# First routing of a two-layer token router: loops written out, and each engine's step takes groups at different stages

### What is the reference?

```
def _L0_ffn_ref(x, Wg, W1, W2):
    ...
    router_logits = jnp.einsum('bsd,de->bse', x, Wg)
    top_logits, top_idx = jax.lax.top_k(router_logits, TOP_K)
    top_w = jax.nn.softmax(top_logits, axis=-1)
    combine = jnp.sum(jax.nn.one_hot(top_idx, E, dtype=x.dtype) * top_w[..., None], axis=-2)
    ...
    for e in range(E):
        h = jax.nn.silu(xt @ W1[e]) @ W2[e]
        out = out + cw[:, e:e + 1] * h
...
x = x + _L0_conv_ref(_ln_c(x), L0_conv_codebook, L0_conv_bias)
t = _to_tokens(x)
t = t + _L0_ffn_ref(_ln_t(t), L0_ffn_Wg, L0_ffn_W1, L0_ffn_W2)
x = _from_tokens(t, x)
x = x + _L1_conv_ref(_ln_c(x), L1_conv_bias, L1_conv_up_filter, L1_conv_down_filter)
t = _to_tokens(x)
t = t + _L1_ffn_ref(_ln_t(t), L1_ffn_router_w, L1_ffn_w1, L1_ffn_w2, L1_ffn_w3)
```

### Which lines change?

In the first routing the loops of all engines are written out over 26 steps. In each step an engine handles several groups: VectorE places group n-6, picks for n-5, normalises n-3 and measures n-2; TensorE ranks n-5, makes logits of n-4 and turns n-3; ScalarE takes the exponent of n-5, copies n-3 and takes the root of n-2. Group 0 goes ahead of the others by two steps and has them to itself. The normalisation's mean and root have a ring of two buffers, and a semaphore of their own behind the reciprocal. The factor products and the splits of factors and weights move from the end to steps 14 to 17. GpSimd's scatters and SyncE's loads keep their order.

```diff
--- before.py
+++ after.py
-NORM_STEPS, PICK_STEPS, PLACE_STEPS = 3, 5, 4
+NORM_STEPS, PICK_STEPS, PLACE_STEPS = 2, 5, 4
...
-    def __init__(self, nc, ctx, sem, name, eps):
+    def __init__(self, nc, ctx, sem, name, eps, ring=1):
         sb = lambda n, s: ctx.enter_context(nc.sbuf_tensor(f"{name}_{n}", s, F32))
-        self.nc, self.eps = nc, eps
-        self.stats, self.mv = sb("stats", [P, IG, 6]), sb("mv", [P, IG, 2])
-        self.rstd, self.shift = sb("rstd", [P, IG]), sb("shift", [P, IG])
-        self.chain, self.beat = sem(f"{name}_chain"), sem(f"{name}_beat")
+        self.nc, self.eps, self.ring = nc, eps, ring
+        self.stats, self.mv = sb("stats", [P, IG, 6]), sb("mv", [P, ring, IG, 2])
+        self.rstd, self.shift = sb("rstd", [P, ring, IG]), sb("shift", [P, IG])
+        self.chain, self.beat, self.inverted = sem(f"{name}_chain"), sem(f"{name}_beat"), sem(f"{name}_inverted")
         self.var_ready, self.std_ready, self.shifted, self.act_beat, self.applied = (sem(f"{name}_{n}") for n in ("var", "std", "shift", "act_beat", "applied"))
 
 
+def norm_slot(m, g):
+
+    return g % m.ring if m.ring > 1 else 0
+
+
...
 def norm_scale(m, dve, ig, q):
 
     nc, px, g = m.nc, pixels(q), QT * ig + q
-    ch = Chain(dve, m.chain, NORM_STEPS * g + 2)
+    i = norm_slot(m, g)
     need(dve, m.std_ready, g + 1)
-    ch.after(nc.vector.reciprocal(m.rstd[0:px], m.rstd[0:px]))
+    nc.vector.reciprocal(m.rstd[0:px, i], m.rstd[0:px, i]).then_inc(m.inverted, 1)
+    need(dve, m.inverted, g + 1)
...
@@ -838,7 +845,7 @@
 
     with ExitStack() as ctx:
         sem = ctx.enter_context(stage_semaphores(nc, "r0_"))
-        ro = Router(nc, ctx, sem, r, 0, xs)
+        ro = Router(nc, ctx, sem, r, 0, xs, norm_ring=2)
         fa, fb = (ctx.enter_context(nc.sbuf_tensor(n, [P, N_UP * PPX], F32)) for n in ("factor_a", "factor_b"))
         down_b = ctx.enter_context(nc.sbuf_tensor("down_b", [P, N_DOWN * TPX], F32))
         x_in = [sem(f"x_in{q}") for q in range(QT)]
@@ -849,7 +856,14 @@
                           c0_x[0:CP, ig * SIDE * IG:(ig + 1) * SIDE * IG, :].rearrange("p n c -> p (n c)")).then_inc(x_out[ig], 16)
 
         block = ctx.enter_context(nc.Block())
-        LAST = (IMAGE_GROUPS - 1, QT - 1)
+        APPLY, LOGITS, PICK, PLACE, FIRST = 1, 2, 3, 4, 2
+        STEPS, WEIGHTS_AT = GROUPS + PLACE + FIRST, 14
+
+        def lagged(n, lag):
+
+            if n == lag:
+                return [(0, 0)]
+            return [divmod(n - lag - FIRST, QT)] if 1 <= n - lag - FIRST < GROUPS else []
 
         @block.sync
         def _(sp):
@@ -884,65 +898,65 @@
             for ig in range(1, IMAGE_GROUPS):
                 store_x(act, ig)
 
-            def step(ig, q):
-                last = before(ig, q)
-                norm_root(ro.norm, act, ig, q)
-                if last:
-                    route_exponent(ro, act, *last)
-                route_copy_rows(ro, act, ig, q)
-                route_copy_turned(ro, act, ig, q)
-            groups(act, step)
-            route_exponent(ro, act, *LAST)
-
-            act.wait_ge(w_in, 32)
-            nc.scalar.activation(wt.w1h[:], wt.w1f, ACT.Copy).then_inc(w_split, 1)
-            act.wait_ge(g_ready, 1)
-            nc.scalar.activation(r.gh[:], fa[:], ACT.Copy).then_inc(gh_ready, 1)
+            for n in range(STEPS):
+                for ig, q in lagged(n, PICK):
+                    route_exponent(ro, act, ig, q)
+                for ig, q in lagged(n, APPLY):
+                    route_copy_rows(ro, act, ig, q)
+                    route_copy_turned(ro, act, ig, q)
+                for ig, q in lagged(n, 0):
+                    norm_root(ro.norm, act, ig, q)
+                if n == WEIGHTS_AT:
+                    act.wait_ge(w_in, 32)
+                    nc.scalar.activation(wt.w1h[:], wt.w1f, ACT.Copy).then_inc(w_split, 1)
+                if n == WEIGHTS_AT + 2:
+                    act.wait_ge(g_ready, 1)
+                    nc.scalar.activation(r.gh[:], fa[:], ACT.Copy).then_inc(gh_ready, 1)
 
         @block.gpsimd
         def _(pool):
             route_clear(ro, pool)
-            groups(pool, lambda ig, q: route_scatter(ro, pool, ig, q))
+            for n in range(GROUPS):
+                route_scatter(ro, pool, *divmod(n, QT))
             route_finish(ro, pool)
 
         @block.tensor
         def _(pe):
 
-            def step(ig, q):
-                last = before(ig, q)
-                if last:
-                    route_ranks(ro, pe, *last)
-                route_turn(ro, pe, ig, q)
-                route_logits(ro, pe, ig, q)
-            groups(pe, step)
-            route_ranks(ro, pe, *LAST)
+            for n in range(STEPS):
+                for ig, q in lagged(n, PICK):
+                    route_ranks(ro, pe, ig, q)
+                for ig, q in lagged(n, LOGITS):
+                    route_logits(ro, pe, ig, q)
+                for ig, q in lagged(n, APPLY):
+                    route_turn(ro, pe, ig, q)
             route_count_all(ro, pe)
 
         @block.vector
         def _(dve):
 
-            def step(ig, q):
-                last = before(ig, q)
-                need(dve, x_in[q], 16 * CGS * (ig + 1), ro.norm.beat)
-                norm_measure(ro.norm, dve, ig, q, r.x[0:pixels(q), bass.ds(QT * ig + q, 1)].rearrange("p a t c -> p (a t) c"))
-                if last:
-                    route_pick(ro, dve, *last)
-                norm_scale(ro.norm, dve, ig, q)
-                route_normalise(ro, dve, ig, q)
-                if last:
-                    route_place(ro, dve, *last)
-            groups(dve, step)
-            route_pick(ro, dve, *LAST)
-
-            dve.wait_ge(factors_in, 64)
-            nc.vector.scalar_tensor_tensor(fa[:], fa[:], 4.0, fb[:], ALU.mult, ALU.mult).then_inc(g_ready, 1)
-            route_place(ro, dve, *LAST)
+            for n in range(STEPS):
+                for ig, q in lagged(n, PLACE):
+                    route_place(ro, dve, ig, q)
+                for ig, q in lagged(n, PICK):
+                    route_pick(ro, dve, ig, q)
+                for ig, q in lagged(n, APPLY):
+                    norm_scale(ro.norm, dve, ig, q)
+                    route_normalise(ro, dve, ig, q)
+                for ig, q in lagged(n, 0):
+                    need(dve, x_in[q], 16 * CGS * (ig + 1), ro.norm.beat)
+                    norm_measure(ro.norm, dve, ig, q, r.x[0:pixels(q), QT * ig + q])
+                if n == WEIGHTS_AT + 1:
+                    dve.wait_ge(factors_in, 64)
+                    nc.vector.scalar_tensor_tensor(fa[:], fa[:], 4.0, fb[:], ALU.mult, ALU.mult).then_inc(g_ready, 1)
+                    nc.vector.tensor_tensor(r.down[:], r.down[:], down_b[:], ALU.mult)
+                if n == WEIGHTS_AT + 2:
+                    dve.wait_ge(w_split, 1)
+                    nc.vector.tensor_tensor(wt.w1l[:], wt.w1f, wt.w1h[:].bitcast(F32), ALU.subtract)
+                if n == WEIGHTS_AT + 3:
+                    dve.wait_ge(gh_ready, 1)
+                    nc.vector.tensor_tensor(r.gl[:], fa[:], r.gh[:].bitcast(F32), ALU.subtract)
             route_make_table(ro, dve)
-            nc.vector.tensor_tensor(r.down[:], r.down[:], down_b[:], ALU.mult)
-            dve.wait_ge(gh_ready, 1)
-            nc.vector.tensor_tensor(r.gl[:], fa[:], r.gh[:].bitcast(F32), ALU.subtract)
-            dve.wait_ge(w_split, 1)
-            nc.vector.tensor_tensor(wt.w1l[:], wt.w1f, wt.w1h[:].bitcast(F32), ALU.subtract)
 
 
 class Experts:
```

More of the change, by code:

```diff
@@ L421, in norm_measure @@
     for t in range(IG):
-        ins = nc.vector.bn_aggr(m.mv[0:px, t, :], m.stats[0:px, t, :])
+        ins = nc.vector.bn_aggr(m.mv[0:px, i, t, :], m.stats[0:px, t, :])
     ch.after(ins)
-    nc.vector.tensor_scalar(m.rstd[0:px], m.mv[0:px, :, 1], m.eps, None, ALU.add).then_inc(m.var_ready, 1)
+    nc.vector.tensor_scalar(m.rstd[0:px, i], m.mv[0:px, i, :, 1], m.eps, None, ALU.add).then_inc(m.var_ready, 1)
 def norm_root(m, act, ig, q):
-    px = pixels(q)
+    px, i = pixels(q), norm_slot(m, QT * ig + q)
     need(act, m.var_ready, QT * ig + q + 1)
-    m.nc.scalar.activation(m.rstd[0:px], m.rstd[0:px], ACT.Sqrt).then_inc(m.std_ready, 1)
+    m.nc.scalar.activation(m.rstd[0:px, i], m.rstd[0:px, i], ACT.Sqrt).then_inc(m.std_ready, 1)
 def norm_scale(m, dve, ig, q):
     nc, px, g = m.nc, pixels(q), QT * ig + q
-    ch = Chain(dve, m.chain, NORM_STEPS * g + 2)
+    i = norm_slot(m, g)
     need(dve, m.std_ready, g + 1)
-    ch.after(nc.vector.reciprocal(m.rstd[0:px], m.rstd[0:px]))
+    nc.vector.reciprocal(m.rstd[0:px, i], m.rstd[0:px, i]).then_inc(m.inverted, 1)
+    need(dve, m.inverted, g + 1)
 def norm_apply(m, dve, ig, q, out, x):
-    px = pixels(q)
+    px, i = pixels(q), norm_slot(m, QT * ig + q)
     for t in range(IG):
-        ins = m.nc.vector.tensor_scalar(out[:, t, :], x[:, t, :], m.mv[0:px, t, 0:1], m.rstd[0:px, t:t + 1],
```

(13 more changed lines are left out.)

### What did one profiled run look like?

One profiled execution on the slowest core, in us unless ns is written; L12 is line 12 of the kernel. 1 busy time (PEld: TensorE's weight loads), 2 busy tenths in 40 slices (PEclk: granted clock), 3 DMA queues, 4 the chain that ended last, 5 costly groups with the idle time before them and its releaser, 6 DMA issues. The chain is left out here.

```text
span 1537.8 us, 30157 instructions
## 1 busy us (share of the span) xinstructions
PE 1115.6 (73%) x6195; PEld 881.0 (57%) x6196; DVE 976.8 (64%) x3803; ACT 645.5 (42%) x1295; POOL 732.2 (48%) x703
## 2 busy tenths in 40 slices
PE   0599133330099999999559989789797699999930
PEld 0599033330099999999435555455464577777720
DVE  6766266656066666666474867677765688787844
ACT  2465144441044444444333655545646244444410
POOL 0332177778434444444460464574545655555520
PEclk9999555555599999999779999999898699999965
DMA  9232685411122222222340021121101232222259
GB/s 223 63 107 63 148 259 90 79 48 51 38 68 62 62 62 61 63 62 62 94 140 1 22 71 36 51 56 31 27 24 46 77 82 78 79 77 79 80 128 263
DMA packets 138856, 123.55 MB, mean 80 GB/s; under 512 B 65814, under 2 KB 119311, under 8 KB 137409
## 3 DMA queue, kind: packets, MB, share of 16 engines
q1 hardware_dynamic: 107149, 72.91, 19.5%
q0 software_dynamic: 19968, 39.44, 8.1%
q10 hardware_dynamic: 11667, 10.46, 2.4%
HBM read 72.74 MB, written 51.06 MB: 81 GB/s over the span
## 5 line engine op out<-in xcount | busy, mean ns | idle before, releaser
L645 POOL DMA_INDIRECT routed<-r_xn,r_slot x320 | 339.5, 1061 | 283.3 <-DVEq L634 159.8
L1013 POOL DMA_INDIRECT answers<-e_y,e_dest x152 | 145.0, 954 | 199.8 <-ACT e_y L1128 194.7
L1013 POOL DMA_INDIRECT answers<-c_c x152 | 145.6, 958 | 113.1 <-issue 67.7
L1407 PE MATMUL c_pz<-c_c,down 116*120 116x512 f32 (+1 forms) x392 | 193.3, 609 | 0.0
L1180 DVE COPY e_ht<-e_ps_ht 128x512 f32<-128x512 f32 x152 | 105.1, 692 | 121.5 <-PE e_ps_ht L1059 121.4
L1069 PE MATMUL e_ps_y<-w,e_ht 128*128 x1216 | 160.6, 275 | 0.0
L1069 PEld LDWEIGHTS e_ps_y<-w,e_ht 128*128 128x128 f32 x1216 | 147.8, 192 | 0.1
L1381 PE MATMUL c_py<-c_xh,gl 121*116 121x512 f32 (+1 forms) x196 | 120.4, 614 | 36.7 <-DVE c_xl L1510 32.9
L1520 DVE SCALAR_TENSOR_TENSOR c_c<-c_a 116x1024 f32<-116x1024 f32 (+1 forms) x60 | 74.9, 1249 | 69.6 <-ACT c_a L1465 68.3
L1123 ACT ACTIVATE e_h<-e_ps_h 128x512 f32<-128x512 f32 x154 | 92.0, 597 | 60.6 <-PE e_ps_h L1049 60.6
L1465 ACT ACTIVATE c_a<-c_py 116x512 f32<-116x512 f32 x116 | 68.4, 590 | 97.9 <-PE c_py L1381 97.4
(11 more groups left out here) (206 smaller groups left out, 2929.5 us busy)
## 6 DMA issues: line engine op xcount, KB each, us to landing
answers<-answers SPq DMA_DIRECT2D x32, 480.0 KB, 6.0
e_xg<-routed SPq DMA_DIRECT2D x159, 66.0 KB, 1.8
c_c<-routed SPq DMA_DIRECT2D x159, 66.0 KB, 1.8
c_w<-in_w SPq DMA_DIRECT2D x26, 393.8 KB
routed<-r_xn,r_slot POOLq DMA_INDIRECT x320, 2.4
c_x<-in_xh SPq DMA_DIRECT2D x4, 1170.0 KB, 14.5
w1l<-in_w SPq DMA_DIRECT2D x2, 2048.0 KB, 10.6
out<-x ACTq DMA_DIRECT2D x16, 240.0 KB
```

Of the source, the lines that this page charges most:

```text
L645: ro.nc.gpsimd.indirect_dma_start(ro.xs, bass.IndirectOffsetOnAxis(ap=ro.slot[0:px, q, c:c + 1], axis=0), ro.xn[0:px, q, k, t, :], None).t ...
L1013: ex.nc.gpsimd.indirect_dma_start(ex.ys, bass.IndirectOffsetOnAxis(ap=ex.dest[:, s:s + 1], axis=0), ex.y[:, s, :], None).then_inc(ex.store ...
L1407: ins = nc.tensor.matmul(ps_z[q % 3][0:rows, :], r.down[0:PPX, m * TPX:m * TPX + rows], c[0:PPX, p % R, :], start=p == ROWS * q, stop=p == ...
```

### How fast was the old version?

| | |
|---|---|
| time before, median of 3 (lowest to highest) | 1537.89 us (1535.16 to 1540.35) |
| profiled execution: its time, its span | 1539.91 us, 1537.8 us |
| busy in the span: TensorE, VectorE, ScalarE, GpSimd | 73%, 64%, 42%, 48% |
| first routing, from the first store of pixels to the last scatter's issue | 156.4 to 407.3 us |
| TensorE's granted clock from 156 to 400 us | 0.50 to 0.55 of full speed |

### What was predicted before the run?

GpSimd's scatters, issued almost without a break, were taken to set the end of the stage. 1537.9 us plus 10.7 lost waiting for group 2's slots, with the toll's difference 0, perhaps +1, gave about 1548, range 1542 to 1553.

### Did it help?

New time over old: 1.0064, so slower.

| | before | changed |
|---|---|---|
| median (lowest to highest), 10 runs each | 1538.30 us (1533.74 to 1541.69) | 1547.26 us (1543.19 to 1551.85) |
| profiled span | 1537.8 us | 1548.0 us |
| GpSimd's first scatter begins | 193.37 us | 193.29 us |
| GpSimd's last scatter begins | 406.41 us | 415.10 us |

The changed kernel is slower: ratio 1.0064, 95% interval 1.0047 to 1.0081. The work on each engine is the same to within 4 us of busy time, as the head of the page after shows (busy us, share of the span, instructions).

A forecast was written before the change was run, and what follows sets the result against it.

The forecast's parts named there:

- GpSimd sets the end of this phase and is full: First routing: GpSimd's 160 scatters run almost without a break, 10.3 us per group of eight; the next phase waits for the last.
- The first scatter stays near 193.4 us: GpSimd, group 0: it still passes alone, its pick ending near 189.9 us, so its first scatter stays near 193.4.
- Group 5's pixels hold back group 2's slots: VectorE measures group 5 (pixels at 221.9 us) before placing group 2: slots at 224.7, wanted at 214.0, 10.7 us lost.
- No starving before that: GpSimd, groups 0 and 1: scatters counted without a gap, 193.4 + 2 x 10.3, so group 2 is wanted at 214.0 us.
- The toll that scatters pay beside VectorE's products and splits only moves: Scatters beside VectorE's weight split and factors: toll of 6.4 us and 1.4 more recurs mid-phase; difference 0, perhaps +1.
- The way to the other side: GpSimd: all scatters at 0.92 us return 11.2 us; with part of the 7.8 toll hidden, about 1532; over 0.3% faster 0.06.

### Why was the prediction right?

The main cause of the slowdown: the new order makes VectorE wait for the pixels of group 5 before it places group 2, these pixels are queued behind the factors and weights, and GpSimd, whose scatters fill the phase, stands idle for 8.29 us, of which 0.30 is usual, and nothing gives them back. The kernel went from 1538.30 to 1547.26 us. With that one wait put into the kernel before, and nothing else, it took 1548.18 us; with the pixels of groups 5 to 9 loaded ahead of the weights the changed kernel took 1539.81 us; with groups 5 and later held back by three steps, the loads as late as ever, 1538.72 us; the kernel before beside them took 1538.93 us.

Step by step, as the prediction had it:

- *GpSimd sets the end of this phase and is full.* Shown. Outside the two new gaps its scatters follow at 0.30 to 0.31 us, before and after, and the lateness of its last scatter (8.7 us) reappears as that of the expert phase. It is also why nothing was gained: with group 2's dependency on the late pixels removed in either way, the written-out, four-stage steps took the same time as the loops, with ratios to the kernel before of 1.0004 [0.9994, 1.0015] and 1.0007 [0.9992, 1.0021]. TensorE waited for ScalarE's turned rows for 10.9 us before and not at all after, between 206 and 396 us; that bought nothing.
- *The first scatter stays near 193.4 us.* It began at 193.29.
- *Group 5's pixels hold back group 2's slots: 10.7 us lost.* The mechanism is right and the size was too large by 2.7, since this gap lost 7.99 us. The first scatter of group 2 was forecast at 224.7 us, 2.8 behind the pixels at 221.9, and wanted at 214.0. The pixels were there at 220.06; measuring and placing took 2.7 from there, of the 2.8 in the forecast, and 0.94 more passed between the end of the cast (222.76) and the scatter (223.70), which the sum had left out. So the slots came 1.0 us earlier than forecast. The other 1.7 is next.
- *No starving before that.* Wrong, and small: the prediction looked at group 2 alone. Group 1, which is placed three steps behind group 0, also came late, and GpSimd idled 1.62 us before it, 1.32 above the usual. This is VectorE's own work and not a wait: from its placing of group 0 to that of group 1 it waited only 0.34 us. Group 2 was wanted at 215.7 and not at 214.0; 1.3 of these 1.7 us are that gap, the rest is mostly two longer scatters in group 0 (1.24 and 1.09 us). The two gaps together lose 9.3 us where 10.7 were forecast. The first gap stayed, at 1.64 us, in the kernel with the pixels first, and that kernel still tied with the one before.
- *The toll that scatters pay beside VectorE's products and splits only moves.* Right in kind: 7.8 us before, 6.5 after. In the kernel before one scatter began beside the end of one VectorE operation and sat through two more (370.71 to 378.08 us; the last, the subtraction of the weights, ended at 377.21). In the changed kernel that subtraction began 1.04 us before a scatter did, and only the rest of its 4.41 us was paid. With products and splits back at the end the kernel took 1546.69 us against 1547.26, which is not told apart.
- *The way to the other side: written-out scatters might all take the 0.92 us of the last group, 11.2 us in all.* It did not happen: 30 of 160 took under 0.96 us after, 32 before. The 0.92 was read as a matter of the code and goes with the group's size: all of these scatters, before and after, are in groups 4, 9, 14 and 19, the ones with 96 pixels instead of 120, of which the last group is one. The 11.2 us also counted the 32 scatters that had 0.92 already.

The forecast difference was 10.7 us and the measured one, between the medians, 9.0. Up to the last scatter the traces account for it: 9.3 us of idle time in place of 10.7, 1.3 less toll, and 0.8 more in the other scatters make the 8.8 measured. That the forecast of 1548 lies only 0.7 from 1547.26 is in part luck: the 0.8 had no term in it, and the kernel before took 0.4 us more in the result than the 1537.9 that the sum starts from.

### What carries over to other kernels?

When a pipeline is deepened, list for each in-order engine what it now waits for before it hands work to the saturated engine; the oldest group must not stand behind the newest group's load, least of all where a bulk load is queued in between. Shorter or more parallel steps on engines that were ahead of the saturated one bought nothing here. Either cure, the small urgent loads ahead of the bulk or a held-back newest stage, gave the loss back here, as far as the runs resolve, and both only tied with the kernel before.

### What was not expected of the hardware?

The scatter's pace hardly depends on what the other engines do, except beside VectorE's operations of 1.4 us and more that read two arrays: 0.99 us for 120 pixels and 0.92 for 96, in the written-out and the looped code alike.

Beside those the scatters are held, and by a fixed amount: one that begins while such an operation runs ends 0.86 to 0.88 us behind that operation or the next, and 0.81 in the one case with 96 pixels (302.53 + 4.18 = 306.71 us, the subtraction's end at 305.90). The number of partitions mattered little: an operation on one partition, of 1.48 us at 377.39 us, held a scatter until 0.88 us behind its end. A reduction of the same length, which reads one array, did not: scatters that began 0.32 us before the end of one, at 363.69 us in the kernel before and at 380.05 in the changed one, took the usual 0.99, where an end 0.87 behind it would have made 1.19. Where such operations follow each other without a break, the scatter at 370.71 us in the kernel before sat through the following ones too, and the one at 289.48 us in the changed kernel ended behind the first; what decides that was not tried. The Trainium skill, "SBUF — State Buffer", section "SBUF: two separate sides", says that a VectorE copy in a two-port mode locks GpSimd out of the port pair that they share, so that it cannot write the descriptors of its own DMAs; of an operation with two inputs in SBUF, as all the blocking ones here are, it says that it locks the pair only against a GpSimd operation that reads SBUF. The trace agrees that two inputs block and one did not; whether it is the scatter's reads that are held, no run shows. The same page of the Trainium skill, in "A bandwidth-pool intuition that's wrong (but worth ruling out)", gives for a DMA beside a copy an end of about 115 ns behind VectorE's; here it is 0.81 to 0.88 us, as if most of the scatter's own 0.92 or 0.99 us were still to be done.

The bulk queue was even: in the five kernels that queue group 5's pixels behind the weights, VectorE's wait for them ended between 220.06 and 221.93 us.
